# A four-layer transformer kernel: dispatch, router, softmax order and stage borders rewritten

## The diff under test

- Softmax of the attentions: the two score banks of 512 columns become one of 1024, with one maximum and one difference per tile instead of two of each.
- Router logits: the gate matrix is padded to 32 columns per tile and becomes the stationary operand; the product comes out transposed, and the dispatch turns it back.
- Dispatch: the scan over tiles is replaced by products with matrices `same` and `earlier`, made in a0 and w2; the owners of tiles are found by a comparison over partitions and a product; ScalarE takes six of eight products of a chunk instead of four. The addition of `post_b` to the last batch moves from the first dispatch to a1.
- The zero rows are sent by the sync engine in a0.
- a1, f1 and a3 no longer close the statistics of their last batch: `LateNorm` does it in f1, w2 and f3, after the first normalisation. In w2 and f1 the first normalisation stands ahead of the masks and constants.
- f1: TensorE turns the batch after next at the end of a batch, behind the last hidden product; two second products follow it.

```diff
+class LateNorm(Norm):
+    def finish(self, dve):
+        k = self.k
+        self.statistics(dve, NT - 1)
+        dve.wait_ge(self.taken, 1)
+        for n in range(NT - TPB, NT):
+            o = dve.bn_aggr(...)
+        o.then_inc(self.var, 1)
+    def last_root(self, pool):
+        k, tiles = self.k, slice(NT - TPB, NT)
+        pool.wait_ge(self.var, 1)
+        pool.tensor_scalar(k.var[:, tiles], k.var[:, tiles], EPS, None, ALU.add).then_inc(self.chain, 1)
+        pool.wait_ge(self.chain, 1)
+        pool.tensor_tensor(k.rstd[:, tiles], k.var[:, tiles], k.half[:, tiles], ALU.pow).then_inc(self.done, 1)
...
 attention, softmax
-                    for g in range(GROUPS):
-                        dve.wait_ge(s_ps, 2 * n + g + 1)
-                        dve.tensor_reduce(mx[g][:, :], wide[g], AX.X, ALU.max).then_inc(s_max, 1)
-                    for g in range(GROUPS):
-                        dve.wait_ge(s_max, 2 * n + g + 1)
-                        dve.tensor_tensor(pr[t % 2][:, g * W:(g + 1) * W]..., wide[g], mx[g]..., ALU.subtract).then_inc(s_sub, 1)
+                    dve.wait_ge(s_ps, GROUPS * (n + 1))
+                    dve.tensor_reduce(mx[:, :], heads(sc_all), AX.X, ALU.max).then_inc(s_max, 1)
+                    dve.wait_ge(s_max, n + 1)
+                    dve.tensor_tensor(heads(pr[t % 2]), heads(sc_all), mx[:, :, None].to_broadcast([P, H, S]),
+                                      ALU.subtract).then_inc(s_sub, 1)
...
 attention, TensorE step
-                            pe.wait_ge(s_sub, 2 * n + g + 1)
+                        pe.wait_ge(s_sub, n + 1)
...
 attention, sync engine
+                if loading:
+                    sp.dma_start(k.zs[0:P, :], k.zero[:, :]).then_inc(k.zeroed, 16)
...
 router
-        for t in range(TPB):
-            for c in range(DC):
-                mm = pe.matmul(dst[:, t * E:(t + 1) * E], zT[:, c, t * P:(t + 1) * P], self.k.gate[:, c, :], ...)
+def gate_products(pe, k, zT, dst):
+    for c in range(DC):
+        for t in range(TPB):
+            mm = pe.matmul(dst[t * GQ:(t + 1) * GQ, :], k.gate[:, c, :], zT[:, c, t * P:(t + 1) * P], ...)
...
 dispatch, TensorE
+                for b in range(AHEAD):
+                    mm = pe.transpose(early[:, b * P:(b + 1) * P], k.lgT[:, b, :], k.ident)
...
+                gate_products(pe, k, zT, lg[:, 0:P]).then_inc(lgT_ps, 1)
+                pe.wait_ge(lgT_copied, 1)
+                pe.transpose(lg[:, P:2 * P], k.lgT[:, AHEAD, :], k.ident).then_inc(lg_ps, 1)
                 pe.wait_ge(chosen_done, 1)
+                for i in range(2):
+                    mm = pe.matmul(told[:, i:i + 1], flat(chosen)[:, i * P:(i + 1) * P], k.cst[:, C_ONE:C_ONE + 1], ...)
                 pe.matmul(pp[:, 0:NT * E], k.cst[:, C_TRI:C_TRI + P], flat(chosen), start=True, stop=False)
-                pe.wait_ge(chosen_done, 2)
-                pe.matmul(pp[:, 0:NT * E], k.cst[:, C_ONE:C_ONE + P], flat(total[:, :, :]), ...)
-                pe.matmul(pp[:, NT * E:NT * E + E], k.cst[:, C_ONE:C_ONE + P], ahead[STEPS % 2][:, NT - 1, :], ...)
+                pe.wait_ge(count_copied, 1)
+                for i in range(2):
+                    pe.matmul(told[:, E:2 * E], counts[:, i, :], k.same[i], ...)
+                for i in range(2):
+                    mm = pe.matmul(pp[:, 0:NT * E], counts[:, i, :], k.earlier[i], ...)
...
 dispatch, ScalarE
+                act.wait_ge(lgT_ps, 1)
+                act.activation(k.lgT[:, AHEAD, :], lg[:, 0:P], ACT.Copy).then_inc(lgT_copied, 1)
+                act.wait_ge(count_ps, 1)
+                act.activation(counts[:, :, :], told[:, 0:2, None].to_broadcast([P, 2, P]), ACT.Copy).then_inc(count_copied, 1)
...
-                    for i in range(NJ // 2):
+                    for i in range(HI_ACT):
...
 dispatch, GpSimd
-                if L == 0:
-                    pool.wait_ge(post_in, 16)
-                    pool.wait_ge(z_done, TPB)
-                    pool.tensor_tensor(xs, xs, post_b[:, None, :].to_broadcast([P, TPB, D]), ALU.add)
...
-                    pool.tensor_tensor(names[s][:, NJ // 2:, 0, :], at_tile[s][:, NJ // 2:, :], hi, ALU.mult)
+                    pool.tensor_tensor(names[s][:, HI_ACT:, 0, :], at_tile[s][:, HI_ACT:, :], hi, ALU.mult)
...
 dispatch, VectorE
-                for i in range(STEPS):
-                    sh, dst = 1 << i, ahead[(i + 1) % 2]
-                    dve.tensor_copy(dst[:, 0:sh, :], src[:, 0:sh, :]).then_inc(v, 1)
-                    then(dve.tensor_tensor(dst[:, sh:NT, :], src[:, sh:NT, :], src[:, 0:NT - sh, :], ALU.add))
-                then(dve.tensor_tensor(total[:, :, :], src[:, :, :], chosen[:, :, :], ALU.subtract))
...
+CHUNKS, HI_ACT = 8, 6
...
 f1, VectorE and GpSimd
+                late.last_root(pool)
...
+                for t in range(TPB):
+                    normalise(0, 0, t)
+                late.finish(dve)
                 dve.wait_ge(w_in, 64)
...
-                for b in range(2):
-                    for t in range(TPB):
-                        normalise(b, b, t)
+                for t in range(TPB):
+                    normalise(1, 1, t)
+                dve.wait_ge(late.done, 1)
...
 f1, TensorE
-                        second(b, s, f)
-                        if f == 5 and after(2):
-                            turn(b + 2, s)
+                        if f == FC - 1:
+                            if after(2):
+                                turn(b + 2, s)
+                            second(b, s, f - 1)
+                        if f != FC - 2:
+                            second(b, s, f)
...
 w2, VectorE
+                normalise(0, 0)
+                late.finish(dve)
                 dve.wait_ge(w_in, 64)
+                then(dve.tensor_scalar(dist[:, :], pt[:, :], k.cst[:, C_P:C_P + 1], None, ALU.subtract))
+                then(dve.tensor_tensor(dist[:, :], dist[:, :], dist[:, :], ALU.mult))
...
-                normalise(0, 0)
                 normalise(1, 1)
+                dve.wait_ge(late.done, 1)
+                dve.wait_ge(ga, 1)
```

More of the change, by code:

```diff
@@ L56 @@
 C_SPARE = C_I + P
-C_N = C_SPARE + NTILES
+C_MINE = C_SPARE + NTILES
+C_WHEN = C_MINE + 1
+C_N = C_WHEN + 2
+GQ = P // TPB
+ROUTE = NB * P + NT * E + E + DC * GQ
 def constants():
@@ L152, in xt, with set_route @@
         return self.x[:, bass.ds(n * D, D)]
+    def set_route(self, room):
+        at = NB * P
+        self.lgT = room[:, 0:at].rearrange("p (b q) -> p b q", b=NB)
+        both = room[:, at:at + NT * E + E].bitcast(BF16)
+        self.earlier = [both[:, i * (NT * E + E):i * (NT * E + E) + NT * E] for i in range(2)]
+        self.same = [both[:, i * (NT * E + E) + NT * E:(i + 1) * (NT * E + E)] for i in range(2)]
+        at += NT * E + E
+        self.gate = room[:, at:at + DC * GQ].rearrange("p (c e) -> p c e", c=DC)
 BANK = 512
@@ L403, in attention @@
         pT = [sb(f"{nm}pT{s}", [P, H // 2, 2, P]) for s in range(2)]
-        mx = [sb(f"{nm}mx{s}", [P, HPC]) for s in range(2)]
+        mx = sb(nm + "mx", [P, H])
         rec = sb(nm + "rec", [P, DC * 2 * P])
         oT = [sb(f"{nm}oT{s}", [P, DC, 2, P]) for s in range(2)]
-        sc_b = [ps(f"{nm}sc{c}", [P, W]) for c in range(2)]
+        sc_all = ps(nm + "sc", [P, GROUPS * W])
+        sc_b = [sc_all[:, g * W:(g + 1) * W] for g in range(GROUPS)]
         tr_b = [ps(f"{nm}tr{c}", [P, SLOTS, P]) for c in range(2)]
@@ L522, in _ @@
                         normed.add_sum(pool, b + 3)
+                    if normed and b == 2:
+                        normed.add_post(pool)
                     if b >= lag:
@@ L537, in _ @@
                         router.add_post(pool, r)
-                for b in range(NB - lag, NB):
+                for b in range(NB - lag, NB if router else NB - 1):
                     out_norm.root(pool, b)
@@ L867, in residual @@
                     dve.tensor_tensor(k.xt(n), bank[:, 0:D], k.xt(n), ALU.add).then_inc(x_added, 1)
-                    dve.wait_ge(x_added, n + 1)
-                    out_norm.statistics(dve, n)
+                    if router or n < NT - 1:
+                        dve.wait_ge(x_added, n + 1)
+                        out_norm.statistics(dve, n)
                 def split_delta():
@@ L920, in step @@
                             statistics(b + 2)
+                        if router and n == 2:
+                            router.order(dve)
                         if t == 3 - lag and b >= lag:
@@ L984, in _ @@
                         take_logits(NB - 3)
-                out_norm.moments(dve, NB - 1)
                 if router:
+                    out_norm.moments(dve, NB - 1)
                     take_logits(AHEAD - 1)
@@ L1024, in dispatch @@
         hot, prod = (old[c].rearrange("p (j t e) -> p j t e", j=TOPK, t=NT) for c in "vo")
-        ahead, total = [prod[:, 0, :, :], rest], eq
+        counts = sb(nm + "counts", [P, 2, P], BF16)
         code = sb(nm + "code", [P, NT])
@@ L1035, in dispatch @@
```

(82 more changed lines are left out.)

128 lines of the change are left out of this document (67 added, 61 removed).

## What the kernel has to compute

```python
x = x + attention(norm(x), ctx, tau, delta, W0...)       # a0: 16 heads of 16, 64 context rows per batch
x = x + moe_norm(norm(x), gate_w, w1, b1, w2, b2, ...)   # m0: 8 experts, best 2, inner and outer layer norm
x = x + attention(norm(x), ctx, tau, delta, W1...)       # a1
x = x + quantum(norm(x), W1, b1, phases, W2, b2)         # f1: relu(h + c * sin(theta + 0.1 h)) W2
x = x + window_attention(ctx, norm(x), len, p_t, Wa, Wc) # w2: masked window, Gaussian weights
x = x + moe(norm(x), router_w, w1, b1, w2, b2)           # m2: 8 experts, best 2
x = x + attention(norm(x), ctx, tau, delta, W3...)       # a3
x = x + ternary(norm(x), w_gate, w_up, w_down)           # f3: quantised gate, up and down products

# the part that the dispatch computes, for m0 and m2
logits = x @ gate_w                                      # [tokens, 8]
topv, topi = top_k(logits, 2); weights = softmax(topv)
```

## Where the time went without the edit

| what | value |
|---|---|
| time, median of 3 runs | 2168.66 us (2168.36 to 2169.7) |
| time of the profiled execution | 2170.43 us |
| its span | 2168.4 us |
| mean granted clock of TensorE, of full speed | 0.943 |
| busy TensorE / its weight loads | 1926.2 us (89%) / 1440.7 us (66%) |
| busy VectorE / ScalarE / GpSimd | 1270.0 us (59%) / 945.1 us (44%) / 628.3 us (29%) |

### One profiled run, no edit

One profiled execution on the slowest core, in us unless ns is written; L12 is line 12 of the kernel. 1 busy time (PEld: TensorE's weight loads), 2 busy tenths in 40 slices (PEclk: granted clock), 3 DMA queues, 4 the chain that ended last, 5 costly groups with the idle time before them and its releaser, 6 DMA issues. The chain is left out here.

```text
span 2168.4 us, 37739 instructions
## 1 busy us (share of the span) xinstructions
PE 1926.2 (89%) x11917; PEld 1440.7 (66%) x11933; DVE 1270.0 (59%) x2818; ACT 945.1 (44%) x2124; POOL 628.3 (29%) x714
## 2 busy tenths in 40 slices
PE   6999579999939996999979669999999995999787
PEld 3676446666626663666667459999999993666455
DVE  5777846666567876788655442222222224998786
ACT  2545334444436643333224233333333332555787
POOL 2222446666536621011001032222222222332000
PEclk9999689999969998999989679999999997999999
DMA  8000221111162004000001411111111114100001
GB/s 284 11 20 21 91 66 63 63 61 61 53 217 73 1 1 170 0 1 0 0 23 47 179 67 36 36 36 36 36 36 36 36 32 170 40 20 2 11 29 39
DMA packets 71268, 119.68 MB, mean 55 GB/s; under 512 B 13665, under 2 KB 54881, under 8 KB 68097
## 3 DMA queue, kind: packets, MB, share of 16 engines
q1 hardware_dynamic: 55904, 78.89, 10.5%
q0 software_dynamic: 13680, 37.37, 5.5%
q10 hardware_dynamic: 1584, 2.13, 0.3%
HBM read 87.03 MB, written 31.33 MB: 55 GB/s over the span
## 5 line engine op out<-in xcount | busy, mean ns | idle before, releaser
L1548 ACT ACTIVATE e_hT<-psum,x_bt 128x128 f32<-128x128 f32 x568 | 154.6, 383 | 340.3 <-PE psum L1511 340.3
L1511 PEld LDWEIGHTS psum<-e_xT,e_w 128*128 128x128 f32 x2272 | 266.2, 193 | 7.4 <-ACT e_xT L1541 3.9
L1511 PE MATMUL psum<-e_xT,e_w 128*128 128x128 f32 x2272 | 266.8, 276 | 3.2 <-ACT e_xT L1541 3.2
L1520 PE MATMUL psum<-m_w,e_hT 128*128 x1136 | 256.8, 379 | 0.0
L1520 PEld LDWEIGHTS psum<-m_w,e_hT 128*128 128x128 f32 x1136 | 210.4, 190 | 25.7
L1570 DVE COPY e_w<-m_w 128x2048 f32 x71 | 87.1, 1227 | 223.9 <-PE psum L1511 222.6
L1367 ACT ACTIVATE e_hT<-psum,x_bt,x_gt 128x128 f32<-128x128 f32 x284 | 106.9, 457 | 143.4 <-PE psum L1334 143.4
L1452 POOL DMA_INDIRECT rows_out<-e_y,dst x106 | 105.6, 997 | 207.0 <-DVE e_y L1580 175.2
L840 DVE TENSOR_REDUCE a_mx<-psum 128x8 f32<-128x512 f32 x192 | 122.7, 681 | 73.1 <-PE psum L587 72.9
L1444 POOL DMA_INDIRECT e_x<-rows_in,src x142 | 142.1, 1001 | 56.4 <-issue 35.3
L730 ACT ACTIVATE a_pT<-psum 128x512 f32<-128x512 f32 x192 | 104.3, 594 | 124.1 <-PE psum L643 124.0
(11 more groups left out here) (313 smaller groups left out, 3590.6 us busy)
## 6 DMA issues: line engine op xcount, KB each, us to landing
m_w<-in_L_ffn_w SPq DMA_DIRECT2D x16, 1024.0 KB, 12.2
m_w<-in_L_ffn_w SPq DMA_DIRECT2D x16, 512.0 KB, 11.7
m_w<-rows_out SPq DMA_DIRECT2D x16, 512.0 KB, 6.0
a_ar_g<-rows_out SPq DMA_DIRECT2D x16, 512.0 KB, 5.2
rows_in<-a_r_z SPq DMA_DIRECT2D x14, 512.0 KB, 2.9
x_res<-in_x SPq DMA_DIRECT2D x8, 512.0 KB, 7.1
m_w<-rows_in SPq DMA_DIRECT2D x8, 512.0 KB, 4.1
out_x<-x_res SPq DMA_DIRECT2D x8, 512.0 KB, 2.9
```

The costliest lines, as they stand in the source:

```text
L1511: mm = pe.matmul(h_b[s][:, f, :], w1[:, kk, f * P:(f + 1) * P], xT[s][:, kk, :], start=(kk == 0), stop=(kk == DC - 1))
L1520: mm = pe.matmul(y_b[s][:, 0:D], hT[s][:, f, :], k.w2[:, bass.ds(e * (FC * D) + f * D, D)], start=(f == 0), stop=(f == FC - 1))
L1548: g = act.activation(hT[s][:, f, :], h_b[s][:, f, :], ACT.Gelu, bias=bt[:, bass.ds(e * FC + f, 1)])
```

## Timing with the edit

Faster: a run takes 1.7% less time than it did.

The changed kernel takes 2132.61 us (median of four runs, 2131.17 to 2134.1) against 2169.18 us before: ratio 0.983, 95% interval 0.9813 to 0.9847, 36.6 us less. Timed again on another occasion it took 2126.92 us (2125.13 to 2133.46), ratio 0.9811 (0.9795 to 0.9828). So times of one and the same kernel on two occasions lie up to 6 us apart.

A forecast was written before the change was run, and what follows sets the result against it. The prediction took TensorE to bound the long stages and VectorE the two dispatches. Its terms summed to 36 to 39 us, cut to 33 us for returning waits: 2136 us, range 2122 to 2151 us.

The forecast's parts named there:

- Router's logits: Router logits in a0 and w2: 32-wide weights take 1.0 us off per batch, seven batches in each stage, 10 us together.
- it counts fully in the first attention: In a0, the 1.0 us taken off each of seven batches shortens the stage in full.
- Half: In the window stage w2, only half of the 1.0 us taken off each of seven batches counts.
- Dispatches: The two dispatches: scan replacement, faster chunk comparisons and quicker logits give 5.5 us each, 11 us for both.
- the chunk's comparison: Each dispatch: with half of GpSimd's product moved to ScalarE, seven of eight comparisons drop 0.45 us, 3.2 us.
- quicker logits give 1 us: Each dispatch: the faster router logits save 1 us.
- The replacement of the scan: Each dispatch: scans go, two more TensorE steps and a ScalarE copy come in, 1.5 us won of 4.65 us.
- f1, forecast 6 to 9 us: f1: second products stand before TensorE's wait for the last q, seven waits totalling 11.8 us; saves 6 to 9 us.
- Borders: Stage borders: earlier normalisation and moved statistics save 5 us into w2, and 2 us at each of two attention borders.
- Merged softmax: Attentions: one maximum and difference per tile saves little, since TensorE already works one tile ahead.
- The forecast's way to a slower kernel: Score banks come free only together; 0.5 us for each of 96 tiles adds 48 us, giving 2184 us; chance slower 0.03.
- The discount: Whole kernel: some of the 36 to 39 us sum reappears as other waits, so 33 us is taken.

## Afterwards

### Why the time fell by the amount forecast, and which terms were off

The kernel was forecast at 2136 us (2122 to 2151) and took 2132.61 us, 36.6 us under the 2169.18 us of before. The main cause lies in the long stages, where TensorE sets the pace: it has less to do for the router, and it waits less at f1's batch ends and at the stage borders. With the router's old products the kernel took 2140.93 us, with f1's old order 2142.44, and with the old stage borders 2139.81: 8.3, 9.8 and 7.2 us more. Those three were timed on another occasion, and the changed kernel itself took 2132.61 us on one and 2126.92 us on another. The traces of the same kernels, read stage by stage, give 9.2 + 2.2 us for the router's products, 7.6 for f1's order and 11.1 for the borders. The two dispatches make up the rest, 8.9 us by the traces before and after, and were not undone by themselves.

- **Router's logits, forecast 10 us: 11.4 us measured, in part by luck.** The forecast took 1.0 us off each of seven batches in a0 and half of that in w2. The products themselves became 1.2 to 1.3 us shorter: 1.95 us (1.85 in w2) with a 128-column stationary operand, 0.64 us with the gate's 32 columns as the stationary one and four tiles in four column groups. By the Trainium skill, TensorEngine Tiling (Array Packing), section When to Use Tiling, a moving operand of 32 columns calls for just this swap of stationary and streaming operand, with fourfold column tiling; the trace agrees. But the step "it counts fully in the first attention" failed: a0 does not hold seven such savings. The seventh product comes after its last residual, and the fourth and fifth stand in one batch that won 1.1 us. The five last batches won 2.9, 3.0, 1.3, 1.1 and 1.3 us. Some 3.3 us of these come from a term that the forecast did not have: behind two of the old products TensorE's granted clock fell to half for 3.5 us (0.51 and 0.55), though TensorE was busy without a pause (2.80 of 2.80 us, 3.30 of 3.30 us), and behind the narrow ones it did not. With the old products put back alone two such falls returned, in the first and the third of these batches, and none of the six traces with narrow products has one there. Why the old products bring it on was not tried.
- **The same in w2: forecast 3.5 of those 10 us, 2.2 measured.** "Half" was too much: 2.2 us with the old products put back, of which 0.43 us in each of four batches. There the end of a batch hangs on ScalarE, which makes the exponential behind 2.07 us of normalisations for the router. With the exponential ahead of them the batch took 12.89 instead of 13.47 us, and the stage 5.0 us less.
- **Dispatches, forecast 5.5 us each (its terms add up to 5.7): 3.8 and 5.1 us.** Two steps failed. The first is the chunk's comparison. The forecast let it fall from 1.20 to 0.75 us in seven of eight chunks, 3.2 us, once GpSimd has half the product to make. But GpSimd's instruction only went from 1.58 to 1.34 us for half the elements, and the next comparison still ran into it: it ends 0.60 us after GpSimd's instruction in both kernels (255.75 and 255.15 us before, 243.24 and 242.64 after), so it fell by the same 0.24 us, to 0.96. Seven times 0.24 is 1.7 us, and the chunk loop took 14.16 instead of 15.82 us in both dispatches. The second is "quicker logits give 1 us". From the stage's last residual to the first count product m0's dispatch took 14.61 us before and 14.64 after, m2's 17.31 and 16.36. In m0 VectorE's choice of experts for the first seven batches now starts 6.9 us after that residual instead of 4.9, as TensorE must first turn their logits back. Against that stands the addition of `post_b` that left this dispatch: beside it one of VectorE's comparisons had taken 1.90 us instead of 0.39. The two were not tried apart. The replacement of the scan was worth 2.0 us in each, more than the 1.5 forecast (4.65 to 2.66 us).
- **f1, forecast 6 to 9 us: 6.9 us in the traces, 7.6 us on undoing it.** The six waits of about 1.3 us at the batch ends are gone, since a transpose and two second products now stand between the last hidden product and the first product that needs all of q. The last batch's 4.1 us stayed; the upper end of the range needed part of it.
- **Borders, forecast 9 us: 10.8 us.** From f1 to w2 5.9 us instead of 5, a3 to f3 3.4 instead of 2, a1 to f1 1.5 instead of 2. The last is the small one: f1's first hidden product needs both batches' transposes, and so VectorE's whole chain of constants in either order; a new stall of 2.1 us in that chain took back part of what the early start gave (last section).
- **Merged softmax, forecast to save little: right.** a3, where the clock did not fall in any of the traces read, took 178.9 us before and with two maxima and two differences again, and 178.5 us merged. In a1 the split form took 1.2 us longer, but there its granted clock was also low for 7 us (0.51), twice as long as in the changed kernel; the 0.4 us in a0 are less than what a0 differs between executions. The forecast's way to a slower kernel, a wait of TensorE at each of 96 tiles, did not come: TensorE idled 1.5 us in all before the transposes that read the differences.
- **The discount.** The forecast took 33 us of a sum of 36 to 39 us, for waits to come back. The spans differ by 36.9 us, so the sum itself was the better number, though not for its own reasons: 3.3 us of clock in a0, which it did not have, and 1.8 us more at the borders stand against 2.1 us too much for the dispatches and 1.3 us too much for w2. What did come back ahead of a3 was no wait but the clock, 1.8 us.
- Open: the dispatches' parts and the zero rows sent by the sync engine were not tried by themselves; a0's first scores moved by -0.5 us in one pair of traces and by +0.3 us in another execution of the same changed kernel, so nothing measurable shows there. From a0's first scores to those of its third tile 7.8 or 10.0 us passed in executions of the same changed kernel, for a reason that stays open; the traces before and after are both of the longer kind, so the 9.8 us of a0 are like against like.

### What to carry to other kernels

Price a saving by the engine that ends the stage: 1.2 to 1.3 us per batch counted whole where TensorE was always busy, and 0.43 us where a softmax chain ended each batch, until the order on ScalarE was mended. Then look at the period of each batch and not only at the sum of the stage: seven expected savings of 1.3 us and the 9.2 us measured agreed, and yet two batches had won 1.6 us each through the clock. Where one engine waits at the end of each round for a long chain, put work that needs nothing of it into the hole, as the turn and two second products here; and let the statistics of a last batch run behind the next stage's first work. When parts of a few microseconds are compared, read the stages and their clock: w2, in kernels that do it alike, moved by 5 us through the clock alone.

### What the runs showed of the hardware

The granted clock of TensorE at the end of w2 differed between executions of one kernel: 0.62 over the last 16.6 us in one, 0.89 over the last 15.4 us in the other, and 1.00 with the split softmax, which does not alter w2; the stage took 114.9, 110.4 and 109.5 us. At the fall to the lower of its two levels (1.2 of 2.4 GHz) TensorE had been busy nearly without a pause since the stage's first batches (95.13 of 98.30 us), and just as busy where no fall followed (91.00 of 93.70 us). In a0 it fell for 3.5 us behind two of the seven old router's products, and in none of six traces behind the new ones.

An eight-column VectorE instruction can take as long as a GpSimd one. Timeline of f1's start in the changed kernel:

```profile
814.62 0.18 DVE L1979 TENSOR_SCALAR f_near<-f_turn 128x8 f32<-128x8 f32 x1
814.74 2.35 POOL L1930 TENSOR_TENSOR x_res<-x_res,f_b 128x1024 f32<-128x1024 f32 x1
814.84 2.28 DVE L1980 TENSOR_SCALAR f_near<-f_near 128x8 f32<-128x8 f32 x1
817.15 0.17 DVE L1981 TENSOR_TENSOR f_near<-f_turn,f_near 128x8 f32<-128x8 f32 x1
```

The instruction at 814.84 takes 2.28 us where its neighbour of the same shape takes 0.18: it starts 0.10 us after GpSimd's addition and ends with it. The early normalisation had let that addition begin in the middle of the chain: with the old borders it began at 818.27 us, behind the chain, and the same instruction took 0.17 us. The Trainium skill, SBUF — State Buffer, section Who interferes with whom, says that VectorE in a two-port mode and GpSimd share a port pair, and that the one which issued first holds it for its whole instruction while the other fully blocks. The length of this instruction agrees; in which mode it ran, no trace shows. The comparison of the dispatch, which reads two inputs, takes 0.75 us alone and 0.96 or 1.20 us where GpSimd's product was there first, and ends 0.60 us after that product in both kernels.
